# Spreading a mask row over partitions with TensorE, and loading query weights and context in pieces, in an 8-core attention kernel

### What does this kernel compute?

```
qn  = layernorm(x, g, b)                       # 100 x 256
q   = qn @ Wq * 64**-0.5                       # 100 x 1024, 16 heads of 64
k,v = split(ctx @ Wkv)                         # 1444 x 1024 each
sim = q @ k^T, and where mask is False: -FLT_MAX
out = softmax(sim) @ v                         # per head; then @ Wo, gate, MLP
```

### What does the change do?

The mask comes as one row of 1444 bytes on one partition, directly after the constants, in place of a load broadcast to 128 partitions after the context. GpSimd casts the row to fp32r; TensorE multiplies a column of ones by it (three products with one row of contraction) into PSUM banks 4 to 6; ScalarE computes the bias row from there, before the queries' product. The dummy products after the variance are now 3 and 4 around these three, where 9 stood. The query weights are loaded in two halves with a semaphore each, the transposed context in three pieces with a semaphore each. ScalarE takes the first context piece between the two query evictions. Some later loads share semaphores (`wv0`, `mid`), so that their readers wait for more of them. The transposes' identity now belongs to the group `ctx`.

```diff
@@ -57,7 +57,7 @@
 QUADS = 4
 ROUNDS = HEADS // QUADS
 HQ = P // QUADS
-EARLY = (3, 2, 9)
+EARLY = (3, 2, 3, 4)
 RING = 3
 FILL0 = (-1, -1, -1, 0, 1, 3, 5, 6, 7)
 TILES1 = ROUNDS * CHUNKS
@@ -171,7 +171,8 @@
         qf = qr[:, 0, :].rearrange("p (r c) -> p r c", r=ROUNDS)
         pthi, ptlo = pt[:, :, 0, :], pt[:, :, 1, :]
         unused = big8[:, :, :].rearrange("p m t -> p (m t)")[:, 0:3 * D].rearrange("p (n d) -> p n d", n=3)
-        mask_u8 = wide[:, 6, 0:SK // 4].bitcast(U8)
+        mask_u8 = wide[0:1, 6, 0:SK // 4].bitcast(U8)
+        mask_row, ones_row = thi[0:1, :], tlo[0:1, 0:P]
 
         wq = early[:, 0:2048].rearrange("p (c n) -> p c n", c=C)
         wk0 = early[:, 2048:3072].rearrange("p (c n) -> p c n", c=M0)
@@ -239,9 +240,10 @@
 
 
         load = {n: sem(f"load_{n}") for n in [
-            "x", "consts", "pos", "ctxT", "wq", "wk0", "gates", "mask", "ctx", "wv0", "wo", "w12", "qkv", "rot", "d1", "l1att", "kst0", "kst1", "kst2", "kst3",
+            "x", "consts", "pos", "ctxT0", "ctxT1", "ctxT2", "wq0", "wq1", "wk0", "mask", "ctx", "wv0", "mid", "rot", "d1", "l1att", "kst0", "kst1", "kst2", "kst3",
             "mem", "gu", "down"]}
         consts = sem("consts")
+        mask_row_ok, mask_mm = sem("mask_row_ok"), sem("mask_mm")
         mean_mm, centred, squared, var_mm = sem("mean_mm"), sem("centred"), sem("squared"), sem("var_mm")
         std_ok, norm_step, norm_ok = sem("std_ok"), sem("norm_step"), sem("norm_ok")
         var_ln, tok_ok, gfold = sem("var_ln"), sem("tok_ok"), sem("gfold")
@@ -340,11 +342,14 @@
 
             ld(x[:, :, :], ins["xT"], "x")
             ld(vec[:, :], ins["vec"], "consts")
-            ld(wq, ins["wq"], "wq")
+            ld(mask_u8, ins["mask"].partition_broadcast(1), "mask")
+            for n in range(2):
+                cols = slice(n * F0 // 2, (n + 1) * F0 // 2)
+                ld(wq[:, :, cols], ins["wq"][:, :, cols], f"wq{n}")
             ld(wk0, ins["wk0"], "wk0")
-            ld(rawT[:, :], ins["ctxT"], "ctxT")
-            ld(mask_u8, ins["mask"].partition_broadcast(P), "mask")
-            ld(ident[:, :], ins["ident"], "mask")
+            for j, (k0, k1) in enumerate(PIECES):
+                ld(rawT[:, k0:k1], ins["ctxT"][:, k0:k1], f"ctxT{j}")
+            ld(ident[:, :], ins["ident"], "ctx")
             ld(rawn[:, 0:FULL, :], ins["ctx"][0:FULL * P, :].rearrange("(c p) d -> p c d", p=P), "ctx")
             ld(rawn[0:TAIL, FULL:CHUNKS, :], ins["ctx"][FULL * P:SK, :].rearrange("(c p) d -> p c d", p=TAIL), "ctx")
             ld(postab, ins["postab"], "pos")
@@ -352,13 +357,13 @@
             ld(tt_i, ins["tt"].partition_broadcast(P), "pos")
             ld(hmask8[:, :], ins["hmask8"], "pos")
             ld(hmask4[:, :], ins["hmask4"], "pos")
-            ld(tgate[:, :], ins["gates"].partition_broadcast(P), "gates")
+            ld(tgate[:, :], ins["gates"].partition_broadcast(P), "wv0")
             ld(wv0, ins["wv0"], "wv0")
-            ld(wo, ins["wo"], "wo")
-            ld(w1, ins["w1"], "w12")
-            ld(w2, ins["w2"], "w12")
+            ld(wo, ins["wo"], "mid")
+            ld(w1, ins["w1"], "mid")
+            ld(w2, ins["w2"], "mid")
             for e in range(2):
-                ld(wqkv[:, e, :, :], ins["qkv"][e], "qkv")
+                ld(wqkv[:, e, :, :], ins["qkv"][e], "mid")
             for e in range(2):
                 ld(wdn1[:, e, :, :], ins["dense1"][e], "d1")
             ld(wck[:, :], ins["wck"], "l1att")
@@ -480,14 +485,21 @@
             start_clock(EARLY[1])
             var(0)
             start_clock(EARLY[2])
+            pe.wait_ge(mask_row_ok, 2)
+            for j, (k0, k1) in enumerate(PIECES):
+                pe.matmul(ps[:, 4 + j, 0:k1 - k0], ones_row, mask_row[:, k0:k1], start=True, stop=True)\
+                  .then_inc(mask_mm, 1)
+            start_clock(EARLY[3])
             pe.wait_ge(norm_ok, 2)
-            pe.wait_ge(load["wq"], 16)
             for m in range(M0):
+                if m % 4 == 0:
+                    pe.wait_ge(load[f"wq{m // 4}"], 16)
                 last = dense(ps[:, 2 + m // 4, (m % 4) * S:(m % 4 + 1) * S],
                              [(wq[:, c, m * P:(m + 1) * P], xn[:, c, :]) for c in range(C)])
                 if m % 4 == 3:
                     last.then_inc(mm["q0"], 1)
             pe.wait_ge(load["wk0"], 16)
+            pe.wait_ge(A0["bias"], NP)
             for xq in range(QP):
                 if xq % 2 == 0:
                     pe.wait_ge(ev["q0"], xq // 2 + 1)
@@ -564,7 +576,7 @@
                 for j in range(NP):
                     s0_piece(0, u, j)
 
-            pe.wait_ge(load["mask"], 32)
+            pe.wait_ge(load["ctx"], 48)
             for k in range(len(UNITS0)):
                 items = plan0(k)
                 for _, it in (i for i in items if i[0] < 0):
@@ -588,7 +600,7 @@
                     if k == len(UNITS0) - 1 and s < NP:
                         k_piece(s)
                     if k == len(UNITS0) - 1 and s == C0_STEP:
-                        pe.wait_ge(load["wv0"], 16)
+                        pe.wait_ge(load["wv0"], 32)
                         pe.wait_ge(a["o_ev"], k)
                         pe.wait_ge(k_fin, NP)
                         c0_heads(range(8)).then_inc(a["c_mm"], 1)
@@ -601,7 +613,7 @@
                                          start=p_ == 0, stop=p_ == M0 - 1)
                 return last
 
-            pe.wait_ge(load["wo"], 16)
+            pe.wait_ge(load["mid"], 16 * 5)
             pe.wait_ge(gfold, C + 1)
             pe.wait_ge(a["c_ev"], 2)
             o0_rows(0, 4)
@@ -616,7 +628,7 @@
                 last = pe.matmul(ps[:, 0, 0:S], wo_mean[:, p_:p_ + 1].to_broadcast([P, P]), big8[:, p_, :],
                                  start=p_ == 0, stop=p_ == M0 - 1)
             last.then_inc(mean_mm, 1)
-            pe.wait_ge(load["w12"], 32)
+            pe.wait_ge(load["mid"], 16 * 5)
             for c in range(C):
                 pe.wait_ge(norm_ok, 2 + c + 1)
                 for m in range(M0):
@@ -639,7 +651,7 @@
 
             var(2)
             pe.wait_ge(xe_l, 1)
-            pe.wait_ge(load["qkv"], 32)
+            pe.wait_ge(load["mid"], 16 * 5)
             for m in range(4):
                 if m == 2:
                     pe.wait_ge(cv_ok, 1)
@@ -1039,30 +1051,35 @@
             act.wait_ge(consts, 1)
             norm(0, None, centre=True)
             a = A0
+            for j, (k0, k1) in enumerate(PIECES):
+                act.wait_ge(mask_mm, j + 1)
+                act.activation(bias[:, k0:k1], ps[:, 4 + j, 0:k1 - k0], ACT.Identity, bias=negbig[:, 0:1], scale=BIG)\
+                   .then_inc(a["bias"], 1)
             act.wait_ge(consts, 3)
-            for half in range(2):
+
+            def q0_even(half):
+
                 act.wait_ge(mm["q0"], half + 1)
                 act.activation(qbd[0:DH0, 4 * half:4 * half + 4, 0, :],
                                ps[0:DH0, 2 + half, 0:4 * S].rearrange("p (m t) -> p m t", m=4), ACT.Copy, scale=DH0 ** -0.5)\
                    .then_inc(ev["q0"], 1)
+
             def t0_hi(j):
                 k0, k1 = PIECES[j]
+                act.wait_ge(load[f"ctxT{j}"], 16)
                 act.activation(thi[:, k0:k1], rawT[:, k0:k1], ACT.Copy).then_inc(a["t_hi"], 1)
 
             def q0_hi(xq):
                 act.wait_ge(a["q_mm"], xq + 1)
                 act.activation(qhi[:, 4 * S * xq:4 * S * (xq + 1)], ps[:, 4 + xq, 0:4 * S], ACT.Copy).then_inc(a["q_hi"], 1)
 
-            act.wait_ge(load["ctxT"], 16)
+            q0_even(0)
             t0_hi(0)
+            q0_even(1)
             q0_hi(0)
             t0_hi(1)
             t0_hi(2)
 
-            act.wait_ge(load["mask"], 32)
-            for k0, k1 in PIECES:
-                act.activation(bias[:, k0:k1], mask_u8[:, k0:k1], ACT.Identity, bias=negbig[:, 0:1], scale=BIG)\
-                   .then_inc(a["bias"], 1)
             for xq in range(1, QP):
                 q0_hi(xq)
 
@@ -1110,13 +1127,13 @@
                         rb0_out(k)
                     if k == len(UNITS0) - 2 and s < M0:
                         if s == 0:
-                            act.wait_ge(load["wo"], 16)
+                            act.wait_ge(load["mid"], 16 * 5)
                         wait(act, wo_sums, s - 2)
                         act.activation(unused[:, s % 3, :], wo[:, s, :], ACT.Copy, scale=1.0 / D, accum_out=wo_mean[:, s:s + 1])\
                            .then_inc(wo_sums, 1)
                     if k == 0 and s == CHUNKS - 1:
                         table(TANH)
-                        act.wait_ge(load["gates"], 16)
+                        act.wait_ge(load["wv0"], 32)
                         act.activation(tgate[:, :], tgate[:, :], ACT.Tanh).then_inc(gates_ok, 1)
                     if k == 1 and s == 0:
                         table(LN_EXP)
@@ -1618,10 +1635,13 @@
             pool.wait_ge(consts, 2)
 
 
```

(5 more changed lines are left out.)

### What does the profiler show before the change?

How to read it: one execution, slowest core, us unless ns; L and a number is a source line. 1 busy time by engine, 2 the same in 40 slices (tenths; PEclk the granted TensorE clock), 3 DMA queues, 4 the chain that set the end, 5 groups by cost and what they waited for, 6 DMA issues and landing times.

```text
span 220.5 us, 4207 instructions; the slowest of 8 cores (219.1 to 220.5 us)
## 1 busy us (share of the span) xinstructions
PE 208.5 (95%) x1621; PEld 169.8 (77%) x1621; DVE 126.5 (57%) x329; ACT 117.5 (53%) x264; POOL 30.8 (14%) x46
## 2 busy tenths in 40 slices
PE   7999899999999999999999999999999799999891
PEld 6997788879978978899997587567777557858491
DVE  0159986568659747323036918898971503265663
ACT  2157866777649956505443931067788233054643
POOL 3003930020000330076000005700000000000000
PEclk9999999999999999999999999999999999999997
DMA  5983399990000000011434442598000000000000
GB/s 77 295 218 66 115 345 348 319 349 11 0 3 0 0 0 3 0 46 32 71 61 68 67 71 43 197 305 267 4 3 0 4 0 0 4 0 0 0 3 19
DMA packets 9238, 18.82 MB, mean 85 GB/s; under 512 B 1946, under 2 KB 6530, under 8 KB 8706
## 3 DMA queue, kind: packets, MB, share of 16 engines
q1 hardware_dynamic: 9218, 18.55, 30.0%
HBM read 16.22 MB, written 0.10 MB: 74 GB/s over the span
## 4 chain that ended last, share of the span: by engine, by line
PE 76%; DVE 14%; ACT 6%; issue 2%; POOL 0%; DVEq 0%; ACTq 0%; POOLq 0%
PE ps L539 11%; PE ps L514 7%; PE ps L523 7%; PE ps L445 6%; PE ps L792 5%; PE ps L806 5%; PE ps L862 4%; DVE wide L1336 3%; DVE negmin L1469 3%; PE ps L475 3%; PE ps L758 3%; PE ps L879 3%; PE ps L943 2%; PE ps L922 2%; PE ps L623 2%
## 5 line engine op out<-in xcount | busy, mean ns | idle before, releaser
L539 PE MATMUL ps<-pt,split 128*128 128x384 f32 (+5 forms) x144 | 35.8, 362 | 0.8 <-DVE pt L1357 0.8
L1080 ACT ACTIVATE pt<-ps 128x384 fp32r<-128x384 f32 (+5 forms) x48 | 23.6, 502 | 19.5 <-PE ps L523 19.4
L1357 DVE TENSOR_TENSOR pt<-ps,pt 128x384 fp32r<-128x384 f32 (+5 forms) x48 | 27.1, 569 | 11.7 <-ACT pt L1080 11.4
L514 PE MATMUL ps<-split,qr 128*128 128x512 f32 (+3 forms) x117 | 31.5, 398 | 0.2 <-DVE negmin L1336 0.2
L1188 ACT ACTIVATE wide<-ps 128x400 f32<-128x400 f32 (+1 forms) x48 | 20.8, 504 | 14.4 <-PE ps L792 14.4
L1336 DVE CUSTOM_DVE_ANT_0 wide<-ps,bias 128x512 f32<-128x512 f32 (+3 forms) x39 | 24.7, 653 | 5.3 <-PE ps L514 5.2
L539 PEld LDWEIGHTS ps<-pt,split 128*128 128x128 f32 (+1 forms) x144 | 23.9, 189 | 4.6 <-DVE pt L1357 2.4
L523 PE MATMUL ps<-ident,wide 128*128 128x128 f32 (+1 forms) x156 | 25.0, 273 | 0.6 <-ACT wide L1073 0.6
L1469 DVE TENSOR_REDUCE negmin<-ps 128x1 f32<-128x512 f32 (+1 forms) x39 | 23.3, 648 | 2.9 <-PE ps L758 2.4
L523 PEld LDWEIGHTS ps<-ident,wide 128*128 128x128 f32 (+1 forms) x156 | 19.3, 137 | 5.3 <-issue 1.4
L514 PEld LDWEIGHTS ps<-split,qr 128*128 128x128 f32 (+1 forms) x117 | 19.8, 185 | 3.1 <-issue 0.6
(11 more groups left out here) (234 smaller groups left out, 327.9 us busy)
## 6 DMA issues: line engine op xcount, KB each, us to landing
early<-in_gu SPq DMA_DIRECT2D x4, 688.0 KB, 9.0
early<-in_w SPq DMA_DIRECT2D x2, 1024.0 KB, 14.4
wqkv<-in_qkv SPq DMA_DIRECT2D x2, 768.0 KB, 16.0
split<-bias SPq DMA_DIRECT2D x32, 45.1 KB
early<-in_down SPq DMA_DIRECT2D x2, 640.0 KB, 11.5
early<-in_wq SPq DMA_DIRECT2D x1, 1024.0 KB, 8.3
early<-in_wo SPq DMA_DIRECT2D x1, 1024.0 KB, 12.5
wgate<-in_wgate SPq DMA_DIRECT2D x2, 512.0 KB, 9.7
```

Source lines behind the costliest of these rows:

```text
L514: last = pe.matmul(dst, w[:, col:col + m], v[:, k0:k1], start=i == 0, stop=i == 2)
L539: last = pe.matmul(ps[:, 6, 0:w], lh[0:kr, c, :], rh[0:kr, tt % RING, 0:w], start=c == 0 and i == 0, stop=c == CHUNKS - 1 and i == 2)
L1080: act.activation(pthi[0:kr, tt % RING, 0:w], ps[0:kr, 3 + tt % RING, 0:w], ACT.Copy).then_inc(a["pt_hi"], 1)
L1357: dve.tensor_tensor(ptlo[0:kr, tt % RING, 0:w], ps[0:kr, 3 + tt % RING, 0:w], pthi[0:kr, tt % RING, 0:w].bitcast(FP32), ALU.subtract).then ...
```

### How long did it take before?

| what | value |
|---|---|
| time, median of 3 (lowest to highest) | 222.15 us (222.03 to 224.12) |
| the profiled execution, its own time | 222.28 us |
| its span on the slowest core (all 8 cores) | 220.5 us (219.1 to 220.5) |
| TensorE busy | 208.5 us, 95% of the span |
| VectorE busy | 126.5 us, 57% |
| ScalarE busy | 117.5 us, 53% |
| GpSimd busy | 30.8 us, 14% |
| mean granted TensorE clock, all cores | 0.991 to 0.999 |

### What did the forecast say?

VectorE, almost without pause from 14.88 us, was taken to set the pace: starting its work earlier moves the whole program. A gain of 0.5 to 0.6 us, carried to the end, gave 221.6 us, between 220.7 and 222.7 us.

### Faster or slower?

Run time went up by 1.2%.

| what | before | after |
|---|---|---|
| time, median of 6 runs each (lowest to highest) | 222.09 us (221.93 to 225.44) | 224.93 us (223.96 to 225.77) |
| profiled execution: time; slowest core's span | 222.28 us; 220.5 us | 225.22 us; 223.1 us |
| spans of its 8 cores | 219.1 to 220.5 us | 218.6 to 223.1 us |
| TensorE busy on the slowest core | 208.5 us | 211.1 us |
| VectorE, ScalarE busy | 126.5, 117.5 us | 127.0, 117.5 us |

The ratio after to before is 1.0115, with a 95% interval of 1.0083 to 1.0148: the changed kernel is slower by 1.15%, about 2.6 us.

What follows compares the result with a forecast made beforehand.

Steps and rivals of the forecast that it cites:

- The query product should not move: TensorE before the query product: seven dummies 3.1 us plus three mask products about 0.7 us, so it starts near 9.9 us, as before.
- The mask row was to be ready when TensorE asks for it: GpSimd's cast of 1444 columns takes about 1.7 us, done near 6 us; TensorE asks for the row near 7.5 us.
- a late mask row: Sign of a slower end: TensorE waits, moving the query product and all that follows; 2.5 us later gives 222.6 us.
- The bias was to move to idle time of ScalarE, worth at most 0.1 us: ScalarE's 1.87 us bias at 16.10 moves to idle time before 12 us; VectorE didn't wait for it, so 0.1 us at most.
- 0.5 to 0.6 us were to come from ScalarE casting the first context piece ahead of the second query eviction: ScalarE's 0.62 us cast goes first, so VectorE's subtraction at 14.88 starts near 14.4, saving its 0.47 us wait.
- The merged semaphores were to cost nothing: Shared load semaphores are waited for long after their loads should have landed, so they cost nothing.

### Why was the prediction wrong?

The prediction was 221.6 us, between 220.7 and 222.7 us, from 222.15 us before: a gain of about 0.5 us. The kernel takes 224.93 us, a ratio of 1.0115 to the kernel before.

**The main cause.** The change puts three products with one row of contraction among the dummy products that keep TensorE working ahead of the query product. On some cores they delay the rise of its clock until the query product is under way: in the profiled execution that product took 5.63 and 4.80 us on two cores and at most 3.79 us on the other six, where the kernel before had at most 3.79 us on all. The product starts 0.63 us later and takes 1.84 us longer on the slowest core, and its span is 2.6 us longer. With the same three products contracting over 128 rows (zeros in 127) the time was 222.43 us, ratio 0.9975 to the kernel before; with nothing but three one-row products between 3 and 4 dummies, where nine stood, in the kernel before it was 225.98 us, ratio 1.0147. Putting the products in costs the time and giving them full height takes it away again, so it is shown that the loss comes from these three products having one row. That two dummies are missing is not the cause by the rows: on the slowest core the clock stayed low through fourteen dummy instructions and over half of the query product's 32, where the kernel before needed at most its 18 dummy instructions on any core. With the mask loaded and its bias computed as before, nine dummies in one row and the rest of the change kept, the time was 222.34 us, ratio 0.9982: what remains of the change gains nothing that can be told from zero.

**"The query product should not move" failed.** This is the step that missed. It priced seven dummies at 3.1 us and the three mask products at 0.7 us, for which it named no row, and took the query product's 3.79 us as given. On the slowest core the dummies took 1.53 and 2.08 us, 0.5 us over that, the mask products 1.57 us, and the query product 5.63 us. The 0.7 us would have been near only at the upper level (0.92 us on core 4). The dummies had been treated as time to fill, whereas what they do is to bring the clock up before real work starts, and the one-row products in their place did not do that here. A hint stood in the trace of the kernel before: the 18 dummy instructions there took 4.02 us on the slowest core and 2.20 us on core 0 (the line below), so the rise fell at different times on different cores, and on the slowest core shortly before the query product. There was little slack left on it.

```profile
5.41 2.20 PE L475 MATMUL ps<-ones,avg 128*128 128x128 f32 x18
```

The Trainium skill (TensorE: Matmul & The Clock Gate, Part 1) says that the clock gate follows how busy TensorE has been, and that the point of transition varies from run to run. The traces agree with the second as far as they go: the rise falls at different times on the cores of one execution, and the long spans fall on other cores in other runs. On the first, the measurement goes further: on core 2 TensorE is busy for all 5.00 us from 5 to 10 us, and with the one-row products the rise still came late; the busy share that a profile gives is not the whole of it.

**The mask row was to be ready when TensorE asks for it: right.** GpSimd's cast took 1.38 us (1.7 was estimated) and ended at 4.66 us on the slowest core, 2.6 us before TensorE's first use; on the core where it ended last, at 5.95 us, TensorE came to it at 6.12 us. The strongest way for the time to end slower was put as a late mask row, and that did not happen; the loss came another way, and was larger.

**The bias was to move to idle time of ScalarE, worth at most 0.1 us: right as far as the rows go.** On the slowest core it runs at 8.11 us for 1.76 us in what was idle time, and VectorE's score pieces had only 0.1 us idle before and have 0.1 us after.

**0.5 to 0.6 us were to come from ScalarE casting the first context piece ahead of the second query eviction: wrong, nothing came of it.** VectorE does begin its subtraction sooner: on core 4 after, at 12.66 us, 0.60 us behind the second eviction at 12.06 us, where it was 1.04 us on the slowest core before (14.88 and 13.84 us). But the first score product begins 2.39 us after that eviction (14.45 us) and began 2.40 us after it before (16.24 us). It stands behind TensorE's key-weight product, of 2.90 us, in both. VectorE's first score piece, too, begins 3.54 us after that eviction in both (15.60 and 17.38 us). VectorE's timeline on core 4 shows where the time went:

```profile
12.66 0.69 DVE L1327 TENSOR_TENSOR split<-rawT,split 128x512 fp32r<-128x512 f32 x1
13.39 0.57 DVE L1333 TENSOR_TENSOR qr<-ps,qr 128x400 fp32r<-128x400 f32 x1
13.88 1.19 DVE L1327 TENSOR_TENSOR split<-rawT,split 128x512 fp32r<-128x512 f32 x2
15.60 0.69 DVE L1353 CUSTOM_DVE_ANT_0 wide<-ps,bias 128x512 f32<-128x512 f32 x1 [0.53 <-PE ps L526]
```

The half microsecond that VectorE gained comes back as 0.53 us of waiting for TensorE's first score product (last line). This compares one core of each profile, which no run isolates. Two chains of nearly equal length met at that point, and the prediction followed only the one that the profile named. On cores where the piece lands late, the new order costs time instead: in the changed kernel core 1's ScalarE waited 2.32 us for it, with the second eviction behind it. The sum of the prediction, 222.15 less 0.5 to 0.6 us, thus had a gain that did not come and left out the loss that did.

**The merged semaphores were to cost nothing: consistent with the runs.** In the kernel without the mask part they were all in place, at a ratio of 0.9982 (0.9959 to 1.0005).

What stays open: why the one-row products delay the rise. It can be the one-row weight load, the one-row moving operand, or the pauses of the weight loads around them (0.23 and 0.57 us on the slowest core, none with 128 rows). From how many rows on it no longer happens is open too, and seven dummies with nothing between them were not run. Nor is it shown why the 128-row kernel comes out at 0.9975 rather than at 1; the kernel before has a few cores with long spans of its own in those runs, up to 222.4 us.

### What carries over to other kernels?

Dummy products that bring TensorE's clock up are not filler time: what is put in their place has to do the same job, so broadcast a row there with a full-height product (the unused rows zero; ratio 0.9975 here), or do it once the clock is up. For the second there are only rows, and no kernel built for it: on core 4 the clock was up before the three one-row products, and it stayed up behind them (eight dummies in 1.16 us, the query product in 3.79 us). Look at all cores and at the slowest of several runs, since the rise falls at another moment on each, and a kernel in which it comes just in time on the profiled core has no slack to give. And before a wait is counted as a gain, look for the second chain that ends at the same instruction.

### What did the hardware show unexpectedly?

The profile's column of the granted clock does not show the late rise of TensorE's clock. These are windows of core 2 after, busy us and count of each engine, then the granted clock, the DMA share and GB/s:

```profile
5.00:10.00 5.00, 5.00 (x18) 4.10 (x19) 1.01 (x4) 2.40 (x5) 0.00 (x0) 1.00 0.94 227
10.00:16.00 6.00, 6.00 (x36) 6.00 (x35) 0.58 (x1) 1.02 (x2) 0.00 (x0) 1.00 1.01 292
```

It reads 1.00, and TensorE is busy throughout, while like instructions take nearly twice as long as on core 4 of the same execution (eight dummies in 2.08 against 1.16 us). The lengths of like instructions, and their count in a window, are what tells the two levels apart here. The Trainium skill (TensorE: Matmul & The Clock Gate, Part 1) names them as 1.2 and 2.4 GHz. The ratio of 1.8 in these rows is near the 2 between them.
